# A threshold search on integer keys in two 16-bit halves, in place of one on floats

### What is the reference?

```python
def balanced_assignment(scores):
    T, E = scores.shape
    C = T // E
    taken = jnp.zeros((T,), dtype=bool)
    parts = []
    for e in range(E):
        s = jnp.where(taken, -jnp.inf, scores[:, e])
        _, idx = jax.lax.top_k(s, C)
        parts.append(idx)
        taken = taken.at[idx].set(True)
    return jnp.concatenate(parts)
...
routed = feat[sort_by_expert].reshape(E, C, D)
h = layer_norm(routed, ln_g, ln_b)
h = jax.nn.gelu(jnp.einsum('ecd,edf->ecf', h, w1) + b1[:, None, :])
h = jnp.einsum('ecf,efd->ecd', h, w2) + b2[:, None, :]
out = routed + h
```

### Which lines change?

Scores become 32-bit keys that sort as integers (`make_keys`), and the search goes over the upper 16 bits, then over the lower 16 (`low_keys`), in five rounds each. The first round of a half has 15 candidates, which are constant, the others seven. Keys and candidates are two-byte numbers, and the comparison's operands are viewed as pairs. The threshold is updated by one multiply-add in place of two steps. The order of the steps on the engines is the same; round 10 is empty.

```diff
-STEPS = 11
+HALF = 5
+STEPS = 2 * HALF
+WEIGHT = (4096, 512, 64, 8, 1)
...
-                ve.scalar_tensor_tensor(masked[:, :], taken[:, :], BIG, src, ALU.mult, ALU.add
+                ve.scalar_tensor_tensor(masked[:, :], scores[:, q, :], 0.0, taken[:, :], ALU.add, ALU.add
                                         ).then_inc(S.masked_ready, 1)
+
+            def make_keys(q):
...
                 ve.wait_ge(S.masked_ready, q + 1)
+                x = masked[:, :].bitcast(I32)
+                link(ve.tensor_scalar(flipped[:, :], x, 31, (1 << 31) - 1, ALU.arith_shift_right, ALU.bitwise_and))
+                link(ve.tensor_tensor(key[:, :], x, flipped[:, :], ALU.bitwise_xor))
+                high = key[:, :].bitcast(I16).rearrange("p (n g) -> p n g", g=2)[:, :, 1]
+                link(ve.tensor_scalar(key16[:, 0, :], high, 32768.0, None, ALU.add))
+
+            def low_keys(q):
...
+                low = key[:, :].bitcast(U16).rearrange("p (n g) -> p n g", g=2)[:, :, 0]
+                link(ve.tensor_scalar(wide[:, :], key16[:, 0, :], thr[:, 0:1], 65536.0, ALU.subtract, ALU.mult))
+                link(ve.tensor_tensor(wide[:, :], wide[:, :], low, ALU.add))
+                link(ve.tensor_scalar(key16[:, 1, :], wide[:, :], 0.0, 65535.0, ALU.max, ALU.min))
...
-                n = 3 if v == 0 else 7
-                if v:
-                    ve.tensor_scalar(cand[:, :], steps[:, v, :], thr[:, 0:1], None, ALU.bitwise_xor
...
-                ve.tensor_tensor(above[:, 0:n, :], masked[:, :].unsqueeze(1).broadcast_to([P, n, NT]),
-                                 c.unsqueeze(2).broadcast_to([P, n, NT]), ALU.is_ge).then_inc(S.above_ready, 1)
+                h, r = v // HALF, v % HALF
+                if v == 0:
+                    make_keys(q)
+                elif r == 0:
+                    low_keys(q)
+                else:
+                    ve.tensor_scalar(cand[:, :, :], steps[:, r, 0:7, :], thr[:, h:h + 1], None, ALU.add
...
+                n, c = (7, cand) if r else (15, top_cand)
+                ve.tensor_tensor(above[:, 0:n, :].rearrange("p c (n g) -> p c n g", g=2),
+                                 key16[:, h, :].rearrange("p (n g) -> p n g", g=2).unsqueeze(1)
+                                 .broadcast_to([P, n, NT // 2, 2]),
+                                 c[:, :, :].unsqueeze(2).broadcast_to([P, n, NT // 2, 2]), ALU.is_ge
+                                 ).then_inc(S.above_ready, 1)
...
-                    ve.tensor_scalar(inc[:, 0:1], digit[:, :], float(1 << (30 - 3 * v)), None, ALU.mult
-                                     ).then_inc(S.inc_ready, 1)
-                    ve.wait_ge(S.inc_ready, (STEPS - 1) * q + v)
-                    ve.tensor_tensor(thr[:, :], thr[:, :], inc[:, 0:1], ALU.bitwise_xor).then_inc(S.thr_ready, 1)
+                if r == 0:
+                    ve.tensor_scalar(thr[:, h:h + 1], digit[:, :], float(WEIGHT[0]), None, ALU.mult
+                                     ).then_inc(S.thr_ready, 1)
+                else:
+                    ve.scalar_tensor_tensor(thr[:, h:h + 1], digit[:, :], float(WEIGHT[r]), thr[:, h:h + 1],
+                                            ALU.mult, ALU.add).then_inc(S.thr_ready, 1)
```

More of the change, by code:

```diff
@@ L28 @@
 I32 = mybir.dt.int32
+I16 = mybir.dt.int16
 F32R = mybir.dt.float32r
-U32 = mybir.dt.uint32
+U16 = mybir.dt.uint16
 ALU = mybir.AluOpType
@@ L133, in tower @@
         tile_f = sb("tile_f", [P, NT])
[L134 to L138, removed]
+        digits_i = sb("digits_i", [P, 15], I32)
+        digits_f = sb("digits_f", [P, 15])
+        steps = sb("steps", [P, HALF, 15, 2])
+        top_cand = sb("top_cand", [P, 15, 2], U16)
         taken = sb("taken", [P, NT])
@@ L141, in tower @@
         masked = sb("masked", [P, NT])
[L142 to L145, removed]
+        flipped = sb("flipped", [P, NT], I32)
+        key = sb("key", [P, NT], I32)
+        key16 = sb("key16", [P, 2, NT], U16)
+        wide = sb("wide", [P, NT])
+        cand = sb("cand", [P, 7, 2], U16)
+        above = sb("above", [P, 15, NT], BF16)
+        cnt = sb("cnt", [P, 15], BF16)
+        flag = sb("flag", [P, 15])
         digit = sb("digit", [P, 1])
-        inc = sb("inc", [P, 3], U32)
-        thr = sb("thr", [P, 1], U32)
+        thr = sb("thr", [P, 2])
         gteq = sb("gteq", [P, 2, NT], BF16)
@@ L222, in tower @@
             score_step scores_saved pool_go dve_go pe_go
-            cand_ready above_ready cnt_ready cnt_psum flag_ready inc_ready thr_ready thr_first
+            cand_ready above_ready cnt_ready cnt_psum flag_ready thr_ready key_steps low_steps
             masked_ready gteq_ready rank_psum place_steps place_of_ready taken_ready onehot_ready list_psum listf_ready list_ready
@@ L353, in _ @@
             const(pl.iota(part_i[:, :], pattern=[[0, 1]], base=0, channel_multiplier=1))
[L354 to L358, removed]
+            n = const(pl.iota(digits_i[:, :], pattern=[[1, 15]], base=1, channel_multiplier=0))
             pl.wait_ge(S.consts, n)
@@ L948, in search_constants @@
                 prep(ve.tensor_copy(digits_f[:, :], digits_i[:, :]))
[L949 to L956, removed]
+                for r in range(HALF):
+                    prep(ve.tensor_scalar(steps[:, r, :, :], digits_f[:, :].unsqueeze(2).broadcast_to([P, 15, 2]),
+                                          float(WEIGHT[r]), None, ALU.mult))
+                prep(ve.tensor_copy(top_cand[:, :, :], steps[:, 0, :, :]))
             def stats(m, pair, stat_sem, mv_sem, src, st, mv):
@@ L1087, in begin_search, with link @@
                 ve.wait_ge(S.taken_ready, q) if q else ve.wait_ge(S.scores_saved, NM)
-                src = scores[:, q, :]
-                ve.scalar_tensor_tensor(masked[:, :], taken[:, :], BIG, src, ALU.mult, ALU.add
+                ve.scalar_tensor_tensor(masked[:, :], scores[:, q, :], 0.0, taken[:, :], ALU.add, ALU.add
                                         ).then_inc(S.masked_ready, 1)
+            def make_keys(q):
+                base = [0]
+                def link(ins):
+                    _link(ve, S.key_steps, 3 * q, base, ins)
@@ L1091, in begin_search, with link @@
                 ve.wait_ge(S.masked_ready, q + 1)
+                x = masked[:, :].bitcast(I32)
[4 more added lines that the diff above has]
+            def low_keys(q):
+                base = [0]
+                def link(ins):
+                    _link(ve, S.low_steps, 3 * q, base, ins)
+                low = key[:, :].bitcast(U16).rearrange("p (n g) -> p n g", g=2)[:, :, 0]
+                link(ve.tensor_scalar(wide[:, :], key16[:, 0, :], thr[:, 0:1], 65536.0, ALU.subtract, ALU.mult))
+                link(ve.tensor_tensor(wide[:, :], wide[:, :], low, ALU.add))
+                link(ve.tensor_scalar(key16[:, 1, :], wide[:, :], 0.0, 65535.0, ALU.max, ALU.min))
@@ L1093, in count_above @@
             def count_above(q, v):
-                if q == E - 1:
+                if q == E - 1 or v >= STEPS:
                     return
-                n = 3 if v == 0 else 7
-                if v:
-                    ve.tensor_scalar(cand[:, :], steps[:, v, :], thr[:, 0:1], None, ALU.bitwise_xor
-                                     ).then_inc(S.cand_ready, 1)
-                    ve.wait_ge(S.cand_ready, (STEPS - 1) * q + v)
-                c = first[:, :] if v == 0 else cand[:, :].bitcast(F32)
@@ L1104, in count_above @@
-                ve.tensor_tensor(above[:, 0:n, :], masked[:, :].unsqueeze(1).broadcast_to([P, n, NT]),
-                                 c.unsqueeze(2).broadcast_to([P, n, NT]), ALU.is_ge).then_inc(S.above_ready, 1)
+                h, r = v // HALF, v % HALF
[5 more added lines that the diff above has]
+                    ve.tensor_scalar(cand[:, :, :], steps[:, r, 0:7, :], thr[:, h:h + 1], None, ALU.add
+                                     ).then_inc(S.cand_ready, 1)
+                    ve.wait_ge(S.cand_ready, (STEPS - 2) * q + v - h)
@@ L1110, in take_digit @@
             def take_digit(q, v):
-                if q == E - 1:
+                if q == E - 1 or v >= STEPS:
                     return
+                h, r = v // HALF, v % HALF
+                n = 7 if r else 15
                 ve.wait_ge(S.cnt_psum, STEPS * q + v + 1)
[L1115 to L1125, removed]
-                else:
-                    ve.tensor_scalar(flag[:, :], banks[7][:, 0:7], C - 0.5, None, ALU.is_ge, ALU.add,
-                                     accum_out=digit[:, 0:1]).then_inc(S.flag_ready, 1)
-                    ve.wait_ge(S.flag_ready, (STEPS - 1) * q + v)
-                    ve.tensor_scalar(inc[:, 0:1], digit[:, :], float(1 << (30 - 3 * v)), None, ALU.mult
-                                     ).then_inc(S.inc_ready, 1)
-                    ve.wait_ge(S.inc_ready, (STEPS - 1) * q + v)
-                    ve.tensor_tensor(thr[:, :], thr[:, :], inc[:, 0:1], ALU.bitwise_xor).then_inc(S.thr_ready, 1)
@@ new lines, in take_digit @@
```

(23 more changed lines are left out.)

### What did one profiled run look like?

The page is one execution under the profiler, slowest core; times in us unless marked ns, Lnnn a source line. Parts: engine busy times, 40 slices in busy tenths (PEclk is TensorE's granted clock), DMA queues, the critical chain, the costliest instruction groups (busy, mean ns, idle before and its releaser), DMA issues.

```text
span 870.2 us, 15042 instructions
## 1 busy us (share of the span) xinstructions
PE 776.0 (89%) x4837; PEld 663.3 (76%) x4837; DVE 721.0 (83%) x1634; ACT 602.8 (69%) x1240; POOL 345.7 (40%) x460
## 2 busy tenths in 40 slices
PE   6999999999999999521499999999999999899996
PEld 5878888888888887410288888878888888798996
DVE  5589999999999999968889898998989989548441
ACT  2589898899889998410475856757667576685772
POOL 5234666665555547420404304334043240432421
PEclk9999999999999999865599999999999999999999
DMA  7311222222222211010403304123041140411210
GB/s 192 118 41 33 57 58 60 63 59 64 65 60 57 58 41 51 24 49 1 152 1 97 100 1 159 43 79 116 9 159 44 24 159 20 159 43 31 63 37 25
DMA packets 33807, 58.11 MB, mean 67 GB/s; under 512 B 5614, under 2 KB 25538, under 8 KB 33730
## 3 DMA queue, kind: packets, MB, share of 16 engines
q0 software_dynamic: 9216, 28.06, 12.0%
q1 hardware_dynamic: 23554, 28.47, 10.0%
q10 hardware_dynamic: 960, 0.63, 0.2%
HBM read 40.23 MB, written 16.91 MB: 66 GB/s over the span
## 4 chain that ended last, share of the span: by engine, by line
PE 27%; DVE 16%; issue 6%; DMA 5%; POOL 2%; ACT 2%; POOLq 0%; DVEq 0%; ACTq 0%
PE bank L1583 13%; PE bank L1600 12%; DMA hrow<-h_rows,lists 5%; DVE onehot L1200 4%; DVE hlo L1248 2%; POOL hrow L492 1%; DVE above L1104 1%; PE bank L1416 1%; DVE xhat L1256 1%; DVE cnt L1108 1%; DVE nlo L1244 1%; DVE lohot L1185 1%; DVE tokhot L1190 1%; ACT nbT L716 1%; PE bank L1598 1%
## 5 line engine op out<-in xcount | busy, mean ns | idle before, releaser
L492 POOL DMA_INDIRECT hrow<-h_rows,lists x64 | 71.2, 1112 | 241.9 <-DVE lists L1211 222.3
L1600 PE MATMUL bank<-w2hi,hhi 128*128 128x256 f32 x512 | 148.5, 290 | 0.0
L1600 PE MATMUL bank<-w2lo,hhi 128*128 128x256 f32 x512 | 144.6, 282 | 0.0
L1600 PE MATMUL bank<-w2hi,hlo 128*128 128x256 f32 x512 | 144.5, 282 | 0.0
L735 ACT ACTIVATE hf<-bank,b1s 128x512 f32<-128x512 f32 x128 | 87.3, 682 | 79.6 <-DVE hlo L1248 38.4
L1248 DVE TENSOR_TENSOR hlo<-hf,hhi 128x512 fp32r<-128x512 f32 x128 | 87.6, 688 | 53.6 <-ACT hhi L742 52.8
L499 POOL DMA_INDIRECT out_rows<-xhat,lists x64 | 66.7, 1042 | 108.5 <-DVE xhat L1256 93.0
L1410 PE MATMUL bank<-proj,eT 128*128 128x265 f32 (+1 forms) x384 | 99.3, 395 | 1.5 <-DVE r L972 1.5
L1600 PEld LDWEIGHTS bank<-w2hi,hhi 128*128 128x128 f32 x512 | 97.6, 191 | 1.7
L1600 PEld LDWEIGHTS bank<-w2lo,hhi 128*128 128x128 f32 x512 | 97.8, 191 | 1.2
L1600 PEld LDWEIGHTS bank<-w2hi,hlo 128*128 128x128 f32 x512 | 97.5, 190 | 0.0
(11 more groups left out here) (209 smaller groups left out, 1914.3 us busy)
## 6 DMA issues: line engine op xcount, KB each, us to landing
h_rows<-hrow SPq DMA_DIRECT2D x16, 520.0 KB, 3.4
w1s<-in_w SPq DMA_DIRECT2D x8, 1024.0 KB, 5.0
w2s<-in_w SPq DMA_DIRECT2D x8, 1024.0 KB, 8.9
erow<-in_table,row_of POOLq DMA_INDIRECT x64, 3.7
b2s<-in_b SPq DMA_DIRECT2D x8, 128.0 KB, 3.3
hrow<-h_rows,lists POOLq DMA_INDIRECT x64, 3.1
out_rows<-xhat,lists POOLq DMA_INDIRECT x64, 2.7
work<-in_proj ACTq DMA_DIRECT2D x1, 340.0 KB, 3.9
```

The costliest lines, as they stand in the source:

```text
L492: pl.indirect_dma_start(grow[:, kb, s, :], None, h1_rows, which).then_inc(g_rows[kb][s], 16)
L1600: x = mm(banks[2 + s][:, 0:D], h[:, f, a], w[:, f, :], start=False, stop=(f == FC - 1 and n == 2))
```

### What were the times without the change?

| what | value |
|---|---|
| median of 3 runs | 871.34 us (870.12 to 871.45) |
| profiled execution, its own time | 871.94 us |
| its span in the trace | 870.2 us |
| TensorE matmul busy | 776.0 us (89%) |
| VectorE busy | 721.0 us (83%) |
| ScalarE busy | 602.8 us (69%) |
| GpSimd busy | 345.7 us (40%) |

### What happened to the run time?

About level: a run takes 0.29% more time than it did.

| | us |
|---|---|
| before, median of 9 runs | 870.7 (869.59 to 872.84) |
| after, median of 9 runs | 873.77 (872.4 to 874.82) |
| ratio after to before | 1.0029, 95% interval 1.0019 to 1.0040 |
| profiled execution after: own time, span | 873.46, 871.7 |

What follows compares the result with a forecast made beforehand. The prediction took the mid-kernel loop of one-hot steps, list, gather and products (about 55.8 us per expert) as the bound; +7, +1.8, -4 and -1 us were summed as +3.5, giving 874.8 us, range 868 to 881.5.

Steps and rivals of the forecast that it cites:

- Faster rounds would hardly bring TensorE forward: Mid-kernel loop: TensorE waits 1.68 us for gathered rows, then runs gapless to the rank matmul, so faster rounds hardly help.
- At most 0.4 us back between the rank matmul and its reader on VectorE: In each loop, between rank matmul (562.17) and VectorE's reader (563.18): at best some 0.4 us comes back.
- The sizes: VectorE step costs: paired comparisons of 448 and 960 elements about 0.36 and 0.63 us, count of 960 1.16 us.
- +1.4 us per loop: Round 0 before the list: list 1.8 us later, less the 0.4, so +1.4 us in five loops, 7 us.
- the strongest way to the other side: List's delay hidden behind the gather queue; only exposed savings and 0.4 us per loop count: 865 us, no separate chance.
- The exposed search, -4 us: Expert 0's wholly exposed search: eight common rounds save 3.7 us, the other rounds and key steps change little; -4 us.
- rounds of expert 1 beside the first gather: Rounds 1 to 4 of expert 1's search, beside the first gather, may return 1 us.
- The sum: Whole kernel: +3.5 us, from 7 us in loops, +1.8 at the first list, -4 exposed search, 1 us returned.

### Why was the prediction right, and for part of it by luck?

**The main cause.** The new search begins with three key steps, a comparison of 960 elements and a count of 960, 1.82 us more than the old short first round, and they stand between the one-hot steps and the list, where VectorE has no idle time and everything after it hangs on the list: the gather, then TensorE's next products. An added idle count of the same length at that place in the old kernel, with the old search, took it from 871.26 to 882.05 us: 10.8 us for six delays of 1.81 us, one for one. With the same first round put out of the way of both VectorE's list and TensorE's products the changed kernel took 858.6 us; the old search took 865.19 us in the best order tried for it. So the search itself is not what made the change slower, 873.77 against 870.7 us, but where its first round stands. Of the 6.6 us between those two orders some 3.5 are the exposed search of expert 0. Part of the rest goes with TensorE's granted clock: with the old search it fell to 0.50 for 3.5 us or more in each inner loop, with the new one in a single loop, which took 54.0 us in place of 53.1. Why it fell in these loops stays open.

**Faster rounds would hardly bring TensorE forward.** Right for the most part. From the gathered rows to the rank matmul (`bank<-gteq,later`, which starts the way from the threshold to the list) TensorE needed 27.77 us before and 27.68 after. With the seven-candidate comparisons made slow again, 1.8 us more for VectorE in each search, the first two loops grew by 0.48 and 0.65 us and the later ones by 0.3 at most.

**At most 0.4 us back between the rank matmul and its reader on VectorE.** In that gap 0.16 us came back. The 0.4 that the sum took off was met all the same, by 0.09 us ahead of the rank matmul and 0.13 from the reader to the one-hot steps, 0.38 together; the two smaller parts were not foreseen.

**The sizes.** Near: paired comparisons 0.396 and 0.658 us (0.36 and 0.63 said), the long count 1.156 (1.16 said), the delay 1.82 us (1.8 said). The Trainium skill, "VectorE: DVE Perf Modes", section "The perf-mode tier table (the rule you actually need)", gives a two-tensor operation twice the rate on bf16 operands and a reduction the single rate alone. The trace agrees and adds that unsigned 16-bit integers do it as well: 0.51 ns an element between 448 and 960 elements in pairs (0.658 less 0.396 us over 512), 0.626 us for 448 two-byte elements unpaired, and 1.04 ns an element for the count.

**+1.4 us per loop.** The step that was mis-sized: the later list, less the 0.4, was to be the whole of it, and the way from the list to the gathered rows was taken as unchanged. The loops grew by 0.62 to 0.78 us. The delay was there in full, but between the list and the gathered rows 0.74 us came back in the loop whose list was written at 576.24 us before and 577.93 after: 0.61 of it in GpSimd's queue (list to fourth gather 6.60 us, before 7.21), the rest behind the fourth gather. The loop after the last search, with no first round in it, even fell by 0.71 us, which the sum didn't have. Five loops thus cost 3.4 us, not 7.

**That gain is not the delay being hidden in the queue**, which was the strongest way to the other side. With the idle count in the old search the queue took 7.21 us as before, so it doesn't take up a delay. It changes with the steps of VectorE that lie beside it: with the new search and slow comparisons it was 6.83 us, with the old search's first round behind the list 6.45, and with the new one's there 7.29. How they lengthen it stays open.

**The exposed search, -4 us.** Near: from the start of the first search to its one-hot steps 32.07 us before and 28.51 after, -3.56. That rounds of expert 1 beside the first gather give back a further 1 us can't be told apart: that loop grew by 0.69 us like the others.

**The sum.** +3.5 us were forecast (the terms as written, 7 and 1.8 less 4 and 1, give +3.8), the runs gave +3.1, and what the two traces place comes to +1.05: +1.82 for the first list, +3.44 for five loops, -3.56 for the exposed search and -0.65 for the last two loops. So the forecast of the time was near partly by luck: a loop term of twice the measured size met a difference of which some 2 us aren't placed, and their cause stays open. Single executions scatter by as much: in eight profiles, four of either search, the first search began between 375.7 and 378.4 us, and the latest was that of the changed kernel.

### What carries over to other kernels?

Before giving a search fewer rounds by a longer first one, look where that first round stands in the order: a step between the producer of a list and its consumer can cost its full length in each loop (here six idle counts did), while the other rounds may be nearly free in either direction. Moving it is not enough if the engine that reads its result has a fixed order too; here the move past the list gave 3.5 us, and moving it further back together with its matmul and those of the next two rounds gave 15 (873.77 to 870.3 and 858.6 us). An order that suits one search need not suit another: the late one that was best for the new search (858.6) was worse for the old one (868.9) than the smaller move (865.2).

### What did the hardware show that was not expected?

GpSimd's step for one gather or scatter takes 0.95 to 1.05 us in some places beside VectorE's search and 1.17 to 1.46 us in others, the same in loop after loop. GpSimd's timeline before and then after, from the list on (start, duration):

```profile
577.22 0.96 POOL L492 DMA_INDIRECT hrow<-h_rows,lists  x1 [24.72 <-DVE lists L1211]
578.48 1.43 POOL L499 DMA_INDIRECT out_rows<-xhat,lists  x1 [0.30 <-DVE xhat L1256]
580.22 1.17 POOL L492 DMA_INDIRECT hrow<-h_rows,lists  x1 [0.31 <-issue]
581.69 1.46 POOL L492 DMA_INDIRECT hrow<-h_rows,lists  x1 [0.30 <-issue]
583.45 0.95 POOL L492 DMA_INDIRECT hrow<-h_rows,lists  x1 [0.30 <-issue]
```

```profile
578.91 0.96 POOL L493 DMA_INDIRECT hrow<-h_rows,lists  x1 [25.71 <-DVE lists L1228]
580.17 1.05 POOL L500 DMA_INDIRECT out_rows<-xhat,lists  x1 [0.30 <-issue]
581.53 0.97 POOL L493 DMA_INDIRECT hrow<-h_rows,lists  x1 [0.30 <-issue]
582.80 1.43 POOL L493 DMA_INDIRECT hrow<-h_rows,lists  x1 [0.30 <-issue]
584.53 0.95 POOL L493 DMA_INDIRECT hrow<-h_rows,lists  x1 [0.30 <-issue]
```

VectorE's small step that makes the candidates, before and then after, in the same stretch:

```profile
579.57 0.32 DVE L1100 TENSOR_SCALAR cand<-steps,thr 128x7 uint32<-128x7 uint32 x1
```

```profile
580.88 0.32 DVE L1122 TENSOR_SCALAR cand<-steps,thr 128x14 uint16<-128x14 f32 x1
```

It takes 0.32 us here and mostly 0.23 us where no gather or scatter of GpSimd is under way, and in both traces GpSimd's second operation ends within 0.02 us of its end (579.91 and 581.22). The Trainium skill, "SBUF — State Buffer", section "Who interferes with whom", says that VectorE and GpSimd share a pair of SBUF ports, that a one-tensor step of VectorE may hold it whole, and that descriptors written by GpSimd wait then. These few rows would fit that, but the two whole traces don't bear it out as the reason for the long steps. Behind 440 us 25 of GpSimd's 120 gathers and scatters after the change had such a step of VectorE beside them, and none of these took over 1.06 us; 23 of the other 95 took 1.1 to 1.48. Before, it was 9 of 29 with one beside them that took over 1.1 us, and 29 of 91 without. What lengthens them stays open.

In the loops TensorE's granted clock fell from 1.00 to 0.50 in stretches of mostly 3.5 us, right behind the list matmuls, where TensorE waits 0.4 to 0.6 us at a time for one-hot steps, or behind the 2.9 us wait for the counts of the moved round; the same waits also stand in loops in which it didn't fall. Where TensorE isn't kept waiting for rows, such a stretch cost 0.9 us (loops of 53.1 and 54.0 us) to 1.4 us (55.0 and 56.4). In the four loops from list 2 to list 6 TensorE waits 0.7 to 1.7 us for gathered rows, before and after, with or without it, and it fell in three of them before and in two after, so it isn't what made the change slower.
